# Another order of the attention tiles of a transformer layer: chunks 1, 2, 3, with chunk 0 inside chunk 3

**Profiler page.** How to read it: one execution, slowest core, us unless ns; L and a number is a source line. 1 busy time by engine, 2 the same in 40 slices (tenths; PEclk the granted TensorE clock), 3 DMA queues, 4 the chain that set the end, 5 groups by cost and what they waited for, 6 DMA issues and landing times.

```text
span 2910.7 us, 45726 instructions; the slowest of 8 cores (2903.1 to 2910.7 us)
## 1 busy us (share of the span) xinstructions
PE 2844.0 (98%) x14224; PEld 1341.7 (46%) x14224; DVE 1521.5 (52%) x2276; ACT 1054.6 (36%) x1378; POOL 724.7 (25%) x650
## 2 busy tenths in 40 slices
PE   5999999999999999999999999998999999999999
PEld 2554464444444444444444444443444444444444
DVE  6842058677578587687686786785111111111111
ACT  3630045456455465455454554563000000000000
POOL 2000013233233333323333332332222222222221
PEclk9999999999999999999999999999999999999999
DMA  9875112222222222222222222258666665666662
GB/s 293 249 202 153 31 45 80 76 75 83 79 78 72 81 82 71 79 82 75 80 77 81 75 83 76 85 170 251 151 147 147 147 153 145 148 148 147 151 145 80
DMA packets 158218, 339.93 MB, mean 117 GB/s; under 512 B 34976, under 2 KB 71200, under 8 KB 156960
## 3 DMA queue, kind: packets, MB, share of 16 engines
q1 hardware_dynamic: 136352, 316.02, 39.9%
q10 hardware_dynamic: 21632, 20.98, 2.4%
HBM read 261.95 MB, written 54.00 MB: 109 GB/s over the span
## 4 chain that ended last, share of the span: by engine, by line
PE 91%; DMA 4%; DVE 2%; ACT 1%; issue 1%; SPq 0%; POOL 0%; ACTq 0%; DVEq 0%; POOLq 0%
PE P L566 35%; PE S L649 20%; PE P L649 10%; PE S L673 8%; PE C L702 8%; PE P L553 5%; DMA st<-wv 1%; PE S L664 1%; PE S L622 1%; PE S L665 1%; PE C L719 1%; DMA wvst<-wv 1%; PE S L539 1%; DVE sacc L903 1%; PE C L528 1%
## 5 line engine op out<-in xcount | busy, mean ns | idle before, releaser
L566 PE MATMUL P<-big,wb 128*128 128x512 bf16 x5120 | 1328.6, 379 | 0.0
L1045 ACT ACTIVATE pT<-S,sml 128x1024 bf16<-128x1024 f32 (+2 forms) x640 | 630.3, 985 | 564.7 <-PE S L673 558.8
L566 PEld LDWEIGHTS P<-big,wb 128*128 128x128 bf16 x5120 | 490.6, 98 | 535.6 <-issue 1.0
L649 PE MATMUL S<-big,wb 128*128 128x512 bf16 x2688 | 597.3, 379 | 0.0
L903 DVE TENSOR_TENSOR sacc<-sacc,pT 128x1024 f32<-128x1024 f32 x288 | 367.0, 1274 | 199.8 <-ACT pT L1045 197.9
L1091 POOL CAST wb<-st 128x1024 bf16<-128x1024 f32 x156 | 283.9, 1820 | 566.7 <-ACT pT L1045 400.9
L1100 POOL TENSOR_TENSOR pT<-pT,cm 128x256 bf16<-128x256 bf16 x256 | 213.0, 832 | 829.6 <-ACT pT L1045 827.6
L649 PEld LDWEIGHTS S<-big,wb 128*128 128x128 bf16 x2688 | 262.9, 98 | 317.0
L1069 ACT ACTIVATE gs<-C 128x512 f32<-128x512 f32 x128 | 76.3, 597 | 818.6 <-PE C L719 818.6
L1112 POOL TENSOR_TENSOR ob<-ob,xr 128x512 f32<-128x512 f32 x128 | 191.4, 1495 | 719.5 <-DVE ob L926 708.8
L702 PE MATMUL C<-pT,vb 128*128 128x512 bf16 (+3 forms) x1280 | 340.0, 347 | 3.5 <-POOL pT L1103 2.2
(11 more groups left out here) (70 smaller groups left out, 1719.1 us busy)
## 6 DMA issues: line engine op xcount, KB each, us to landing
st<-wq SPq DMA_DIRECT2D x128, 512.0 KB, 4.0
st<-wo SPq DMA_DIRECT2D x128, 512.0 KB, 5.8
xs<-x_tok SPq DMA_DIRECT2D x64, 512.0 KB, 7.1
xr<-xT SPq DMA_DIRECT2D x128, 256.0 KB, 4.7
outT<-ob SPq DMA_DIRECT2D x128, 256.0 KB, 3.5
evs<-ev SPq DMA_DIRECT2D x304, 64.0 KB, 2.0
st<-wk SPq DMA_DIRECT2D x32, 512.0 KB, 4.2
ctxs<-ctst SPq DMA_DIRECT2D x120, 128.0 KB, 2.3
```

The costliest lines, as they stand in the source:

```text
L566: mm = pe.matmul(P[u % 2][:, :], wb[i % 2][:, c * 128:(c + 1) * 128], bigc(tc, c), start=(c == 0), stop=(c == NEC - 1))
L649: mm = pe.matmul(obank(u), wb[SIDX[("o", eb)] % 2][:, c * 128:(c + 1) * 128], bigc(tc, c), start=(c == 0), stop=(c == NEC - 1))
L1045: a.activation(pT[PR[n] % 4][:, e0:e1], S[n % 2][:, e0:e1], AF.Exp, bias=sml[:, C_SH:C_SH + 1], scale=ISQ).then_inc(act_d)
```

**Timings so far.**

| | before |
|---|---|
| time, median of 3 runs | 2914.21 us (2912.39 to 2915.74) |
| the profiled execution | 2912.2 us |
| its span on the slowest core (core 2) | 2910.7 us |
| the spans of the cores | 2903.1 to 2910.7 us |
| TensorE busy | 2844.0 us (98%) |
| VectorE busy | 1521.5 us (52%) |
| ScalarE busy | 1054.6 us (36%) |
| GpSimd busy | 724.7 us (25%) |
| chain that ended last, by engine | TensorE 91%, DMA 4%, VectorE 2%, ScalarE 1% |

**Task.**

```python
# x: (8, 2048, 4096); 32 query heads of 128, 8 key/value heads
xn = _layernorm(x, axis=-1)
q, k, v = xn @ Wq.T, xn @ Wk.T, xn @ Wv.T      # by heads; q and k with RoPE
scores = einsum('bhgtd,bhkd->bhgtk', qg, k) / sqrt(128)
scores = where(causal, scores, finfo.min)
ctx = einsum('bhgtk,bhkd->bhgtd', softmax(scores), v)
s = ctx @ Wo.T
router = 8 * softmax(xn @ Wr.T + br)
g = silu(2 * sum_h(router_h * ((xn @ A_h.T) @ B_h.T)))
return x + s * g
```

**Change tried.** Chunk 0 of a head, the short one, moves from the front of the head into the middle of chunk 3. The denominators D move back behind their chunks. Chunks are counted in the new order (chunk()), and each chunk's bank of C and sacc, and the chunk that held it before, stand in the tables BANK and BEFORE. The context loads of the first token chunk shift by some tiles.

```diff
 TILES = []
 for _hg in range(NS):
-    TILES += [(_hg, "A", 0, 0), (_hg, "B", 0, 0)]
+    TILES += [(_hg, "A", 1, 0), (_hg, "B", 1, 0), (_hg, "F", 1, 0), (_hg, "F", 1, 1)]
     if _hg:
         TILES += [(_hg - 1, "D", 3, 0)]
-    for _tq in range(1, 4):
-        TILES += [(_hg, "A", _tq, 0), (_hg, "B", _tq, 0), (_hg, "F", _tq, 0), (_hg, "D", _tq - 1, 0)]
-        TILES += [(_hg, "F", _tq, f) for f in range(1, 2 * _tq)]
+    TILES += [(_hg, "A", 2, 0), (_hg, "B", 2, 0), (_hg, "F", 2, 0), (_hg, "F", 2, 1), (_hg, "D", 1, 0)]
+    TILES += [(_hg, "F", 2, 2), (_hg, "F", 2, 3)]
+    TILES += [(_hg, "A", 3, 0), (_hg, "B", 3, 0), (_hg, "F", 3, 0), (_hg, "F", 3, 1), (_hg, "D", 2, 0)]
+    TILES += [(_hg, "A", 0, 0), (_hg, "B", 0, 0), (_hg, "F", 3, 2), (_hg, "F", 3, 3), (_hg, "F", 3, 4)]
+    if _hg < NS - 1:
+        TILES += [(_hg, "F", 3, 5), (_hg, "D", 0, 0)]
+    else:
+        TILES += [(_hg, "D", 0, 0), (_hg, "F", 3, 5)]
 TILES += [(NS - 1, "D", 3, 0)]
 NT = len(TILES)
+
+
+def chunk(hg, tq):
+
+    return 4 * hg + (2, 0, 1, 3)[tq]
+
+
+
+BANK, BEFORE = {}, {}
+for _hg in range(NS):
+    for _tq in (1, 2, 0, 3):
+        _ck = chunk(_hg, _tq)
+        BANK[_ck] = (_hg + (_tq in (0, 2))) % 2
+        BEFORE[_ck] = max([_c for _c in range(_ck) if BANK[_c] == BANK[_ck]], default=None)
 
 PR, MK, LASTP, D_AT = [], [], {}, {}
 _pr = _mk = 0
 for _n, (_hg, _kd, _tq, _f) in enumerate(TILES):
     PR.append(_pr)
     if _kd == "D":
-        D_AT[4 * _hg + _tq] = _n
+        D_AT[chunk(_hg, _tq)] = _n
     else:
         _pr += 1
         _mk += _kd in "AB"
-        LASTP[4 * _hg + _tq] = _n
+        LASTP[chunk(_hg, _tq)] = _n
     MK.append(_mk)
 LAST_OF = {n: ck for ck, n in LASTP.items()}
...
-    if _kd == "A" and _tq == 0:
+    if _kd == "A" and _tq == 1:
         H_FIRST[_hg] = _n
...
-CTX_TILES = ((6, 8, 10, 12, 14, 16), (17, 19, 21, 23, 25, 27), (29, 31, 33, 35, 37, 39), (41, 42, 43, 44, 45, 46))
+CTX_TILES = ((8, 10, 11, 13, 15, 16), (17, 19, 21, 23, 25, 27), (29, 31, 33, 35, 37, 39), (41, 42, 43, 44, 45, 46))
...
                     if kd == "A":
-                        if ck >= 2:
-                            pe.wait_ge(cx_d, ck - 1)
+                        if BEFORE[ck] is not None:
+                            pe.wait_ge(cx_d, BEFORE[ck] + 1)
                         else:
                             pe.wait_ge(lt_ev, TBL)
-                        if tq == 0 and hg % GQ == 0:
+                        if tq == 1 and hg % GQ == 0:
                             pe.wait_ge(v_ld[h % 2], 16 * (h // 2 + 1))
...
-                        mm = pe.matmul(C[ck % 2][:, t0:t0 + w], vb[h % 2][:, j * 128:(j + 1) * 128],
+                        mm = pe.matmul(C[BANK[ck]][:, t0:t0 + w], vb[h % 2][:, j * 128:(j + 1) * 128],
...
-                    sa = sacc[ck % 2]
+                    sa = sacc[BANK[ck]]
                     p = pT[PR[n] % 4]
                     if kd == "A" and tq == 0:
-                        if ck >= 2:
-                            v.wait_ge(hl_d, ck - 1)
+                        if BEFORE[ck] is not None:
+                            v.wait_ge(hl_d, BEFORE[ck] + 1)
```

More of the change, by code:

```diff
@@ L449, in _ @@
                     hg, _, tq, _ = TILES[n - 1]
-                    ck = 4 * hg + tq
+                    ck = chunk(hg, tq)
                     sp.wait_ge(cx_d, ck + 1)
@@ L647, in o_part @@
                 if eb == 0 and c >= NS - 2:
-                    pe.wait_ge(cx_d, 4 * c + tc + 1)
+                    pe.wait_ge(cx_d, chunk(c, tc) + 1)
                 mm = pe.matmul(obank(u), wb[SIDX[("o", eb)] % 2][:, c * 128:(c + 1) * 128], bigc(tc, c),
@@ L656, in scores @@
                 hg, kd, tq, f = TILES[n]
-                h, ck = hg // GQ, 4 * hg + tq
+                h, ck = hg // GQ, chunk(hg, tq)
                 if n < 2:
@@ L867, in _ @@
                             v.wait_ge(ct_st[ck % 2], 16 * (ck // 2))
-                        v.tensor_tensor(ctst[ck % 2][:, :], C[ck % 2][:, :], rd[:, :], ALU.mult).then_inc(cx_d)
+                        v.tensor_tensor(ctst[ck % 2][:, :], C[BANK[ck]][:, :], rd[:, :], ALU.mult).then_inc(cx_d)
                     else:
                         v.wait_ge(pj_mm, NU - TCH + tq + 1)
-                        v.tensor_tensor(bigc(tq, hg), C[ck % 2][:, :], rd[:, :], ALU.mult).then_inc(cx_d)
+                        v.tensor_tensor(bigc(tq, hg), C[BANK[ck]][:, :], rd[:, :], ALU.mult).then_inc(cx_d)
                 if n < NT and TILES[n][1] != "D":
                     hg, kd, tq, f = TILES[n]
-                    ck = 4 * hg + tq
-                    sa = sacc[ck % 2]
+                    ck = chunk(hg, tq)
+                    sa = sacc[BANK[ck]]
                     p = pT[PR[n] % 4]
                     if kd == "A" and tq == 0:
-                        if ck >= 2:
-                            v.wait_ge(hl_d, ck - 1)
+                        if BEFORE[ck] is not None:
+                            v.wait_ge(hl_d, BEFORE[ck] + 1)
                         v.memset(sa[:, 0:128], 0.0)
```

**Predicted.** It took TensorE to bound heads 0 to 30 of attention, so only idle time could be won. 6.6 + 2 - 3 = 5.6 us, from 2914.2 to 2908.5 us, between 2902 and 2917.

**Effect.** Slower: a run takes 0.81% more time than it did.

The changed kernel takes 2935.4 us (median; 2932.28 to 2940.8), the kernel before 2913.3 us (2911.76 to 2915.74): ratio 1.0081, 95% interval 1.0068 to 1.0095. It is slower by 22 us. Some executions of these kernels ran longer, with a lower granted clock on some of the cores, and all times in this document leave those out. The profiled execution took 2932.28 us, its slowest core is core 5 with a span of 2930.7 us, and the spans go from 2922.7 to 2930.7 us.

A forecast was written before the change was run, and what follows sets the result against it.

The forecast's parts named there:

- denominators in heads 0 to 30: Attention, heads 0 to 30: TensorE's wait for the low half of VectorE's sum should go, winning 6.6 us.
- 2 us in head 31: Head 31, projections run out: of 3.9 us of denominator wait, half counted as won, 2 us.
- new waits: Attention: masks delayed by weight casts, in head 31 too, and context banks handed over three tiles behind; 3 us lost together.
- Context banks are now handed over three tiles behind a denominator: Attention: context-bank hand-over as a new wait, sharing the 3 us loss with masks behind weight casts.
- late masks: GpSimd casts delay chunk 2's second mask, and chunk 3's in head 31; shares the 3 us loss with bank hand-overs.
- The strongest way to the other side: Masks behind casts 0.5 us late in 30 heads: 15 us lost against 8.6, near 2920 us; slower by over 0.2%: 0.15.

**Why the prediction was wrong.**

The prediction said 2908.5 us, 5.6 us faster: 6.6 us won from denominators in heads 0 to 30, 2 us in head 31, 3 us lost to new waits. (2914.2 less 5.6 is 2908.6.)

The main cause of the measured 2935.4 us against 2913.3: in the 23 heads that project only queries, TensorE waits about a microsecond in each for a C bank, as a rule that of chunk 2. On core 5, the slowest of the profiled execution, these waits make 24.9 us, and 4.6 us more in head 31. The bank is late because the multiplication that empties it stands in VectorE's queue behind the folding of chunk 1 (its running sum is added up and split into hi and lo) and a rope (the rotation of a projected query by position), while its operand has been ready for 4 us. Three runs show this, beside which the kernel before took 2911.4 us. With only this multiplication, and that of chunk 0 likewise, put in front of the folding, the changed kernel took 2902.6 us; with only the rope put behind it, 2905.9 us; with only the denominator one tile earlier, 2906.0 us. The first takes folding and rope out of the queue in front of the multiplication, the second the rope, the third the folding, and each makes the changed kernel faster than the one before.

- The step that failed: "Context banks are now handed over three tiles behind a denominator. I take 3 us for these", together with late masks. The place was right, the size was wrong by ten: 29.5 us in 25 waits for banks (28.5 to 32.1 us on the eight cores), 0.9 us for masks. The 3 us were not worked out from rows, though most of what it takes stands in the trace of the kernel before: from the denominator to the moment at which the bank is wanted there are about 6.1 us in the kernel before (6.3 after), and the pieces that the new order puts in between can be added up: matmul to rd (the reciprocal of the denominators, which the multiplication needs) 2.07 us, the rest of a folding about 1.8 us (rd comes when it has begun), a rope of 1.2 us, or of 2.3 to 2.8 us beside GpSimd, and the multiplication 0.7 us. That is 5.8 us with a fast rope and 6.9 to 7.4 us with a slow one. (The slow ropes are those of the changed kernel; in the kernel before, the rope of this place took 1.7 us.) From the end of the multiplication to the start of the matmul that waits for it another 0.36 us pass, so that even a fast rope would have left a margin of only 0.2 us. The hand-over was three tiles long before as well, without a wait, since there the rope came behind the multiplication.
- The denominators were right: their wait for the half lo of the sum was 6.6 us in heads 0 to 30 on core 2, the slowest before, and it is gone in every one of them, with four or five tiles in between. There was even more to win. From the first score to the first of head 31 a core takes 1560.4 us in the kernel before, 1582.7 us in the changed one and 1551.7 us with the multiplication in front of the folding (medians of cores 1 to 5 and 7, whose traces have all score matmuls). So 8.7 us are won there, where TensorE had idled 5.5 us. Between two heads the same denominator tile comes 44.29 us apart in the kernel before and 44.05 us with the multiplication in front of the folding, although the profile shows TensorE busy 199.87 of 200 us before (1000 to 1200 us, where these heads lie): a recorded matmul of 512 columns lasts 379 ns and a new one can start every 216 ns (32 in 6.91 us), so a late start of up to 0.16 us stands in no idle time. The Trainium skill warns of this in "Perfetto Trace Analysis", section "Identifying the Most-Contended Engine": the busy share of matmuls is not a good measure of how close a kernel is to its limit, because they are pipelined. The trace agrees, with 0.24 us a head to be won at a busy share of 99.9%.
- Head 31 was wrong too, by less: 2 us were counted as won, and none were. On the same six cores it takes 44.6 us in the kernel before, from its first score to the second matmul of the gate (43.6 to 46.1), and 45.6 us in the changed one (44.6 to 49.7). Its denominators do wait less, 3.1 to 3.5 us against 5.0 to 5.9, but the late banks take more than that, 4.6 us on core 5.
- The strongest way to the other side was that masks behind the casts of weights come 0.5 us late in each of 30 heads. It named the right size of a loss, half a microsecond or more in every head, and the wrong carrier. GpSimd's cast of weights at tile 5 of a head does take part, by another road. It slows the rope on VectorE; with the cast two tiles later the wait fell from 0.86 to 0.21 us in 14 heads, and the kernel took 2920.4 us (one execution). A late mask did come in head 31, where the prediction had looked for one as well: it cost 0.7 us in the changed kernel, but 6.2 us with the multiplication in front of the folding, where the cast ahead of the mask waited 5.96 us for its weights, and 5.0 and 4.6 us on the slowest cores with the rope behind the multiplication and with the denominator one tile earlier.

The pitch of the heads shows the whole account: the same denominator tile of two heads in a row, TensorE on core 4, in the kernel before, in the changed one, with the cast two tiles later, and with the multiplication in front of the folding.

```profile
1029.55 0.38 PE L664 MATMUL S<-hi,ones 128*128 128x512 bf16 x1
1073.84 0.38 PE L664 MATMUL S<-hi,ones 128*128 128x512 bf16 x1
```
```profile
1028.42 0.38 PE L685 MATMUL S<-hi,ones 128*128 128x512 bf16 x1
1073.50 0.38 PE L685 MATMUL S<-hi,ones 128*128 128x512 bf16 x1
```
```profile
1025.56 0.38 PE L685 MATMUL S<-hi,ones 128*128 128x512 bf16 x1
1069.99 0.38 PE L685 MATMUL S<-hi,ones 128*128 128x512 bf16 x1
```
```profile
1029.59 0.38 PE L685 MATMUL S<-hi,ones 128*128 128x512 bf16 x1
1073.64 0.38 PE L685 MATMUL S<-hi,ones 128*128 128x512 bf16 x1
```

That is 44.29, 45.08, 44.43 and 44.05 us. In such a head the changed kernel loses 1.03 us against the last, of which the waits show 0.85. The first two differ by 0.79 us; 23 such heads make 18 us of the 24 us by which the time from the first score to the gate has grown, and the rest lies in the longer waits of some heads (up to 1.9 us), in the first heads and at the end.

**What to carry to other kernels.**

When a tile moves, follow on each engine what now stands in its queue between the moment at which an operand is ready and the instruction that frees a buffer: the distance in tiles was the same before and after, and the queue in front was not. Compare the time from the producer to the moment at which the buffer is wanted with the sum of the pieces in front, with the slow durations where another engine works beside them, and with the time from the last piece to the start of what waits for it. Here the margin was 0.5 us with a fast rope; 0.36 us of it went into that last step, and ropes 1.1 to 1.6 us slower did the rest. Put the instruction that frees a shared buffer in front of work that nobody is waiting for.

**What the runs showed of the hardware.**

The rope is three additions or multiplications of 128x512 bf16 on VectorE, 0.42 us each when GpSimd is idle. Behind a mask or a cast that GpSimd has begun they last longer, 0.89, 1.07 or 1.25 us in the heads shown, and then end at the same distance behind GpSimd's instruction: in the changed kernel's rows L797 ends at 1233.36, 0.28 us after the mask (1233.08), and L799 at 1234.54, 0.28 us after the cast (1234.26). On the slowest cores of the six kernels all 376 rope operations of over 0.45 us end 0.26 to 0.30 us behind a mask or a cast. The operation is held until GpSimd is done, not slowed in proportion. The Trainium skill describes this in "SBUF — State Buffer", section "SBUF: two separate sides": a VectorE instruction with two inputs in SBUF and a GpSimd instruction that reads SBUF take a shared pair of ports as a lock, and the loser is blocked for the whole instruction. The trace agrees, with 0.47 to 0.83 us for each blocked instruction of the heads shown.
